# Expert-tile tables built with the tile on the partition, and token gathers started between metadata gathers

**Trace summary.** The page is one execution under the profiler, slowest core; times in us unless marked ns, Lnnn a source line. Parts: engine busy times, 40 slices in busy tenths (PEclk is TensorE's granted clock), DMA queues, the critical chain, the costliest instruction groups (busy, mean ns, idle before and its releaser), DMA issues.

```text
span 1293.7 us, 24085 instructions
## 1 busy us (share of the span) xinstructions
PE 1105.7 (85%) x6434; PEld 710.0 (55%) x6435; DVE 771.4 (60%) x1507; ACT 664.4 (51%) x1233; POOL 573.3 (44%) x726
## 2 busy tenths in 40 slices
PE   3388898998989989899888615999999999999996
PEld 1133343343433434334333314888888889888895
DVE  2266676675876767767664252556555555655654
ACT  1068777685876767777667102333333333333332
POOL 5104252534434344444433434555555555555552
PEclk9669998896998979989676557999999999999999
DMA  7649494773955839559565650253635262222220
GB/s 188 87 70 178 146 182 148 101 181 130 143 195 94 199 102 155 195 88 202 205 202 196 207 217 19 40 131 75 167 73 134 37 162 44 33 39 41 33 40 6
DMA packets 69278, 157.98 MB, mean 122 GB/s; under 512 B 12308, under 2 KB 30620, under 8 KB 66868
## 3 DMA queue, kind: packets, MB, share of 16 engines
q1 hardware_dynamic: 34020, 73.90, 29.5%
q0 software_dynamic: 33888, 77.94, 22.2%
q10 hardware_dynamic: 1296, 5.24, 1.1%
HBM read 79.98 MB, written 52.61 MB: 102 GB/s over the span
## 4 chain that ended last, share of the span: by engine, by line
PE 62%; ACT 13%; DVE 10%; issue 7%; DVEq 4%; DMA 3%; POOL 1%; SPq 0%; POOLq 0%; ACTq 0%
PE psMax L662 16%; PE psT L639 13%; PE psO L495 7%; PE psT L484 7%; ACT probs L706 5%; PE psMax L650 4%; PE psM L516 3%; ACT Qs L746 3%; DVE negmax L853 3%; PE psM L546 3%; PE psMax L470 2%; PE psM L530 2%; DMA Qs<-zrows 2%; ACT wsplit L755 2%; DVEq L1129 1%
## 5 line engine op out<-in xcount | busy, mean ns | idle before, releaser
L853 DVE TENSOR_REDUCE negmax<-psMax 128x2 f32<-128x1024 f32 x256 | 310.7, 1222 | 128.8 <-PE psMax L470 127.3
L706 ACT ACTIVATE probs<-psT 128x512 f32<-128x512 f32 x512 | 291.5, 599 | 86.0 <-PE psT L484 80.4
L484 PE MATMUL psT<-Qs,Ks 51*128 51x512 f32 x512 | 233.4, 520 | 43.6 <-ACT probs L706 31.9
L470 PE MATMUL psMax<-Ks,Qs 51*128 51x512 f32 x512 | 227.7, 523 | 22.0 <-DMA Qs<-zrows 18.2
L639 PE MATMUL psT<-Ws,XT 128*128 x852 | 229.9, 405 | 2.5 <-DVE XT L1133 1.3
L662 PE MATMUL psMax<-Ws,hT 128*128 x1704 | 218.1, 284 | 6.8 <-DVE hT L1145 6.8
L662 PEld LDWEIGHTS psMax<-Ws,hT 128*128 128x128 f32 x1704 | 205.3, 188 | 10.0 <-issue 10.0
L484 PEld LDWEIGHTS psT<-Qs,Ks 51*128 51x128 f32 x512 | 92.6, 207 | 187.3 <-ACT probs L706 139.6
L820 ACT CAST hT<-psMax 128x512 fp32r<-128x512 f32 x142 | 76.4, 590 | 226.2 <-PE psMax L650 226.2
L639 PEld LDWEIGHTS psT<-Ws,XT 128*128 128x128 f32 x852 | 151.4, 190 | 29.4 <-issue 3.1
L495 PE MATMUL psO<-probs,V 128*32 128x512 f32 x1024 | 159.3, 699 | 1.2 <-ACT probs L706 1.2
(11 more groups left out here) (162 smaller groups left out, 1306.0 us busy)
## 6 DMA issues: line engine op xcount, KB each, us to landing
wparts<-wsplit POOLq DMA_DIRECT2D x32, 1024.0 KB, 5.5
raw<-W POOLq DMA_DIRECT2D x32, 512.0 KB, 6.5
Ws<-wparts SPq DMA_DIRECT2D x16, 1024.0 KB
Ws<-wparts SPq DMA_DIRECT2D x32, 512.0 KB
Qs<-Qhi SPq DMA_DIRECT2D x32, 256.0 KB
Ks<-Khi SPq DMA_DIRECT2D x32, 256.0 KB
xA<-x SPq DMA_DIRECT2D x9, 512.0 KB, 5.9
cT<-ctxT SPq DMA_DIRECT2D x8, 512.0 KB
```

Of the source, the lines that this page charges most:

```text
L470: last = nc.tensor.matmul(psMax[:, 2 * (qt % 2) + par, :], Qs[rows, q, pair, qt * P:(qt + 1) * P].bitcast(F32R), Ks[rows, q, pair, :].bitc ...
L484: nc.tensor.matmul(psT[:, hh % 2, :], Ks[rows, q, 2 * g + hh // 2, kt * P:(kt + 1) * P].bitcast(F32R), Qs[rows, q, 2 * g + hh // 2, :].bit ...
L706: nc.scalar.activation(probs[:, j % 2, hh, :], psT[:, hh % 2, :], ACT.Exp, scale=SCALE).then_inc(exp_rd, 1)
L853: v.tensor_reduce(both[:, :, QT * (pair % 2) + qt], psMax[:, 2 * (qt % 2):2 * (qt % 2) + 2, :], AX, ALU.max, negate=True).then_inc(max_rd, 1)
```

**Starting point.**

| what | value |
|---|---|
| device time of the profiled execution | 1295.25 us |
| its span in the profile | 1293.7 us |
| TensorE matmul busy | 1105.7 us (85%) |
| VectorE busy | 771.4 us (60%) |
| ScalarE busy | 664.4 us (51%) |
| GpSimd busy | 573.3 us (44%) |
| mean granted clock of TensorE | 0.897 |
| chain that ended last | TensorE 62%, ScalarE 13%, VectorE 10%, issue 7%, DMA 3% |

**Computes.**

```python
x = x + xattn(layernorm(x), ctx)              # 8 batches x 512 tokens, 16 heads of 16
# mixture of experts on h = layernorm(x): 8 experts, 256 -> 1024 -> 256, capacity C = 2048
logits = h @ Wg
idx1, idx2 = best, second best expert of softmax(logits)
w1, w2 = gate1 / (gate1 + gate2), gate2 / (gate1 + gate2)
pos1 = rank of the token among the first choices of its expert
pos2 = off[expert] + rank among the second choices   # off: first choices of that expert
keep  = pos < C
ye = gelu(xe @ W1 + b1) @ W2 + b2             # for each expert, on its kept tokens
out = x + ye[idx1, pos1] * w1 * keep1 + ye[idx2, pos2] * w2 * keep2
```

**Modification.** The tables are built with the tile on the partition: the comparison of a tile's number with the bounds of the eight experts is [128 x 8] instead of [128 x 71 x 8], the sums over experts give one number for each partition, and three [128 x 128] arrays (table row, weight picked, expert) are then made along the free axis. TensorE transposes the three into `psM` and VectorE copies them into `rows_i`, `pick` and `expert_i`. At GpSimd the first gathers stand in the order meta 0, meta 1, tokens 0, meta 2, tokens 1, meta 3, tokens 2, meta 4, where it was meta 0 to 4 and then tokens 0 to 2. The steps of the tiles are not touched.

```diff
@@ -138,7 +138,7 @@
         rows_i = at("rows_i", [P, TILES + RING], I32)
         pick = at("pick", [P, TILES, 2])
         base = at("base", [P, 2, E])
-        tio = at("tio", [P, TILES])
+        tio = at("tio", [P, P])
         pio = at("pio", [P, 1])
         eio = at("eio", [P, E])
         ex = at("ex", [P, 10, E])
@@ -161,8 +161,9 @@
 
         wo_sb = at("wo_sb", [P, KD, D])
 
-        big = nc.alloc_sbuf_tensor_at("big", [P, 2, TILES, E], F32, offset=place[0])
-        tab = nc.alloc_sbuf_tensor_at("tab", [P, 10, TILES], F32, offset=place[0] + 4 * 2 * TILES * E)
+        tab = nc.alloc_sbuf_tensor_at("tab", [P, 5, P], F32, offset=place[0])
+        each = nc.alloc_sbuf_tensor_at("each", [P, 5, E], F32, offset=place[0] + 4 * 5 * P)
+        at_t = nc.alloc_sbuf_tensor_at("at_t", [P, 10], F32, offset=place[0] + 4 * 5 * P + 4 * 5 * E)
         oN = at("oN", [P, 2, T])
         oq = at("oq", [P, QT, D])
         npad = at("npad", [P, 2, QT, P])
@@ -272,6 +273,8 @@
         empty_st = sem("empty_st")
         zeroed = sem("zeroed")
         scat = sem("scat")
+        tab_done = sem("tab_done")
+        tab_tr = sem("tab_tr")
         tiles_done = sem("tiles_done")
         w_raw = [sem(f"w_raw{i}") for i in range(2)]
         w_hi = sem("w_hi")
@@ -610,6 +613,12 @@
                 job(NB, TAIL, name, 0)
 
 
+            pe.wait_ge(job_rd, number(NB, TAIL, "Pp") + 1)
+            pe.wait_ge(tab_done, 1)
+            for i, k in enumerate((0, 1, 3)):
+                last = nc.tensor.transpose(psM[:, i * P:(i + 1) * P], tab[:, k, :], ident[:, :])
+            last.then_inc(tab_tr, 1)
+
             def expert_of(t):
                 return pe.value_load(expert_i[0:1, bass.ds(t, 1)], min_val=0, max_val=E - 1)
 
@@ -1044,13 +1053,12 @@
                         gates(NB, part)
 
 
-            def e_(i):
-                return ex[:, i, :].unsqueeze(1).to_broadcast([P, TILES, E])
-
             dve.wait_ge(pv_mm, 16 * NB)
             dve.wait_ge(route, NB)
             dve.drain()
             v.tensor_tensor(ex[:, 0:2, :], count[:, :, :], base[:, :, :], ALU.subtract)
+            v.memset(ex[:, 6, :], 1.0)
+            v.memset(rows_i[:, TILES:TILES + RING], NREG * REGION)
             dve.drain()
             v.tensor_scalar(ex[:, 2, :], ex[:, 0, :], float(CAP), None, ALU.min)
             dve.drain()
@@ -1058,63 +1066,59 @@
             dve.drain()
             v.tensor_tensor(ex[:, 3, :], ex[:, 3, :], ex[:, 1, :], ALU.min)
             dve.drain()
-            v.tensor_tensor(ex[:, 4, :], ex[:, 2, :], ex[:, 3, :], ALU.add)
-            dve.drain()
-            v.tensor_scalar(nint[:, :], ex[:, 4, :], float(P - 1), None, ALU.add)
+            v.tensor_tensor(ex[:, 5, :], ex[:, 2, :], ex[:, 3, :], ALU.add)
+            dve.drain()
+            v.tensor_scalar(nint[:, :], ex[:, 5, :], float(P - 1), None, ALU.add)
             dve.drain()
             v.tensor_scalar(nint[:, :], nint[:, :], 7, None, ALU.arith_shift_right)
             dve.drain()
 
 
-            v.tensor_scalar(ex[:, 5, :], nint[:, :], 1.0, None, ALU.max)
-            v.memset(ex[:, 6, :], 1.0)
-            dve.drain()
-            v.tensor_tensor_scan(ex[:, 7, :], ex[:, 6, :], ex[:, 5, :], 0.0, ALU.mult, ALU.add)
-            dve.drain()
-            v.tensor_tensor(ex[:, 8, :], ex[:, 7, :], ex[:, 5, :], ALU.subtract)
-            dve.drain()
-            wide_t = tio[:, :].unsqueeze(2).to_broadcast([P, TILES, E])
-            v.tensor_tensor(big[:, 0, :, :], wide_t, e_(8), ALU.is_ge)
-            v.tensor_tensor(big[:, 1, :, :], wide_t, e_(7), ALU.is_ge)
-            dve.drain()
-
-            v.tensor_reduce(tab[:, 9, :], big[:, 1, :, :], AX, ALU.add)
-            v.tensor_tensor(big[:, 0, :, :], big[:, 0, :, :], big[:, 1, :, :], ALU.subtract)
+            v.tensor_scalar(ex[:, 4, :], nint[:, :], 1.0, None, ALU.max)
+            dve.drain()
+            v.tensor_tensor_scan(ex[:, 7, :], ex[:, 6, :], ex[:, 4, :], 0.0, ALU.mult, ALU.add)
+            dve.drain()
+            v.tensor_tensor(ex[:, 8, :], ex[:, 7, :], ex[:, 4, :], ALU.subtract)
+            v.tensor_scalar(each[:, 1, :], ex[:, 7, :], pio[:, :], None, ALU.is_le)
             v.tensor_scalar(after_i[:, :], ex[:, 7, :], 1.0, None, ALU.add)
             dve.drain()
-            v.tensor_scalar(expert_i[:, :], tab[:, 9, :], float(E - 1), None, ALU.min)
-            dve.drain()
-            for i, src in enumerate((e_(8), e_(2), e_(4))):
-                v.tensor_tensor(big[:, 1, :, :], big[:, 0, :, :], src, ALU.mult)
-                dve.drain()
-                v.tensor_reduce(tab[:, i, :], big[:, 1, :, :], AX, ALU.add)
-                dve.drain()
-            first, kept1, kept, which = (tab[:, i, :] for i in (0, 1, 2, 9))
-            v.tensor_tensor(tab[:, 4, :], tio[:, :], first, ALU.subtract)
-            dve.drain()
-            v.tensor_scalar(tab[:, 4, :], tab[:, 4, :], float(P), pio[:, :], ALU.mult, ALU.add)
-            dve.drain()
-            v.tensor_tensor(tab[:, 5, :], tab[:, 4, :], kept1, ALU.is_lt)
-            v.tensor_tensor(tab[:, 6, :], tab[:, 4, :], kept, ALU.is_lt)
-            v.tensor_scalar(tab[:, 7, :], kept1, -1.0, float(REGION), ALU.mult, ALU.add)
-            dve.drain()
-            v.tensor_scalar(tab[:, 8, :], tab[:, 5, :], -1.0, 1.0, ALU.mult, ALU.add)
-            v.tensor_copy(pick[:, :, 0], tab[:, 5, :])
-            dve.drain()
-            v.tensor_copy(pick[:, :, 1], tab[:, 8, :])
-            v.tensor_tensor(tab[:, 7, :], tab[:, 7, :], tab[:, 8, :], ALU.mult)
-            dve.drain()
-            v.tensor_tensor(tab[:, 4, :], tab[:, 4, :], tab[:, 7, :], ALU.add)
-            dve.drain()
-            v.scalar_tensor_tensor(out=tab[:, 4, :], in0=which, scalar=float(2 * REGION), in1=tab[:, 4, :],
-                                   op0=ALU.mult, op1=ALU.add)
-            dve.drain()
-            v.tensor_scalar(tab[:, 4, :], tab[:, 4, :], -float(NREG * REGION), None, ALU.add)
-            dve.drain()
-            v.tensor_tensor(tab[:, 4, :], tab[:, 4, :], tab[:, 6, :], ALU.mult)
-            dve.drain()
-            v.tensor_scalar(rows_i[:, 0:TILES], tab[:, 4, :], float(NREG * REGION), None, ALU.add)
-            v.memset(rows_i[:, TILES:TILES + RING], NREG * REGION)
+
+
+            v.tensor_scalar(each[:, 0, :], ex[:, 8, :], pio[:, :], None, ALU.is_le)
+            v.tensor_reduce(at_t[:, 0:1], each[:, 1, :], AX, ALU.add)
+            dve.drain()
+            v.tensor_tensor(each[:, 0, :], each[:, 0, :], each[:, 1, :], ALU.subtract)
+            v.tensor_scalar(at_t[:, 6:7], at_t[:, 0:1], float(2 * REGION), -float(NREG * REGION), ALU.mult, ALU.add)
+            v.tensor_scalar(at_t[:, 8:9], at_t[:, 0:1], float(E - 1), None, ALU.min)
+            dve.drain()
+            v.tensor_tensor(each[:, 2:5, :], ex[:, 2:9:3, :], each[:, 0, :].unsqueeze(1).to_broadcast([P, 3, E]), ALU.mult)
+            v.tensor_scalar(tab[:, 3, :], tio[:, :], 0.0, at_t[:, 8:9], ALU.mult, ALU.add)
+            dve.drain()
+            v.tensor_reduce(at_t[:, 1:4], each[:, 2:5, :], AX, ALU.add)
+            dve.drain()
+            kept1, kept, first = (at_t[:, i:i + 1] for i in (1, 2, 3))
+            v.tensor_scalar(at_t[:, 4:5], first, pio[:, :], -float(P), ALU.subtract, ALU.mult)
+            v.tensor_scalar(at_t[:, 5:6], kept1, -1.0, float(REGION), ALU.mult, ALU.add)
+            v.tensor_scalar(at_t[:, 7:8], kept1, -float(REGION), None, ALU.add)
+            dve.drain()
+            v.tensor_scalar(tab[:, 0, :], tio[:, :], at_t[:, 4:5], None, ALU.add)
+            dve.drain()
+            v.tensor_scalar(tab[:, 1, :], tab[:, 0, :], kept1, None, ALU.is_lt)
+            v.tensor_scalar(tab[:, 2, :], tab[:, 0, :], kept, None, ALU.is_lt)
+            dve.drain()
+            v.tensor_scalar(tab[:, 4, :], tab[:, 1, :], at_t[:, 7:8], at_t[:, 5:6], ALU.mult, ALU.add)
+            dve.drain()
+            v.tensor_tensor(tab[:, 0, :], tab[:, 0, :], tab[:, 4, :], ALU.add)
+            dve.drain()
+            v.scalar_tensor_tensor(out=tab[:, 0, :], in0=tab[:, 0, :], scalar=at_t[:, 6:7], in1=tab[:, 2, :],
+                                   op0=ALU.add, op1=ALU.mult)
+            dve.drain()
+            v.tensor_scalar(tab[:, 0, :], tab[:, 0, :], float(NREG * REGION), None, ALU.add).then_inc(tab_done, 1)
+            dve.wait_ge(tab_tr, 1)
+            v.tensor_copy(expert_i[:, :], psM[:, 2 * P:2 * P + TILES])
+            v.tensor_copy(rows_i[:, 0:TILES], psM[:, 0:TILES])
+            v.tensor_copy(pick[:, :, 0], psM[:, P:P + TILES])
+            v.tensor_scalar(pick[:, :, 1], psM[:, P:P + TILES], -1.0, 1.0, ALU.mult, ALU.add)
             dve.drain()
             v.tensor_copy(ex[:, 9, :], ex[:, 0, :]).then_inc(tiles_done, 1)
 
@@ -1290,7 +1294,7 @@
                    allow_small_or_imprecise_dtypes=True)
             g.iota(count[:, :, :], [[REGION, 2], [2 * REGION, E]], base=0, channel_multiplier=0,
                    allow_small_or_imprecise_dtypes=True)
```

(7 more changed lines are left out.)

**After the run.** The kernel now needs 0.62% less time.

The changed kernel took 1285.78 us, the median of 20 executions, against 1293.40 us for 20 of the kernel before; the medians lie 7.6 us apart. The measured ratio is 0.9938, with a 95% interval of 0.9921 to 0.9955: 8.0 us faster, between 5.8 and 10.2 us. The profiled execution took 1285.59 us and its span is 1284.1 us, against 1293.7 us before.

The account below looks back on a forecast made before the run. The prediction took TensorE to bound the tiles from the first transpose, after a serial chain in the gap before them. Tables 1.4 us plus gathers 5.9 us gave 1292.5 - 7.3 = 1285.2 us, range 1281.5 to 1289.0.

Parts of the forecast that it names:

- a serial chain through GpSimd's queue: Gap between routing and first expert tile: VectorE's tables, GpSimd's metadata gathers, first token gather; bringing tile 0 forward shifts the rest.
- one metadata gather in place of four: First gathers on GpSimd: only meta 1 lies between meta 0 and tokens 0, 3.3 us instead of 9.2, 5.9 us earlier.
- Nothing in the queue is given back: GpSimd's queue after tokens 0: tokens 1 comes 3.3 us later, before TensorE asks; the queue's total is unchanged.
- the feared 0.12 us more in each: Strongest opposite case: GpSimd's queue and TensorE in another phase, each of 71 steps waits longer, 8.5 us, giving about 1293.7 us.
- 7 us for the new chain: VectorE's tables after the last small operation: about 5 us operations, 1 transposes, 1 copies, against 12.6 us; ready near 770.
- so of 5.6 us only about 1.4 us count: Start of GpSimd's gathers: the new tables save 5.6 us, but waiting for the scatters leaves about 1.4 us of gain.
- The tables' term: The shorter tables' share of the forecast gain, ahead of GpSimd's first metadata gather: 1.4 us.
- the landing of the last scatter: End of GpSimd's wait before the gathers: last scatter issued at 771.32, landing some 2.4 us later, near 773.7.
- perhaps a little sooner: Landing of the last scatter, possibly ahead of 773.7 because VectorE is idle earlier; no size given.
- 1.4 + 5.9 = 7.3 us: Whole gain forecast in the gap before the first expert tile: tables 1.4 us plus gathers 5.9 us.

**Why the prediction was right, and where it was off by a term.**

**The main cause: the first token gather no longer stands behind five metadata gathers.** The prediction said that the gap between routing and the first expert tile is a serial chain through GpSimd's queue, and that one metadata gather in place of four between the first one and the token gather brings it 5.9 us forward. Measured: 3.30 us from the first metadata gather to the first token gather, where it was 9.18; 5.88 us. With the new order alone put into the old kernel the first tokens reached TensorE 5.96 us earlier and the kernel took 0.9971 of its time (0.9948 to 0.9993); with both halves of the change it took 0.9938 (0.9921 to 0.9955), 8.0 us less. The times alone would not rank the halves: with the new tables alone the ratio was 0.9976 (0.9956 to 0.9997), and both medians lie 5.1 us below the old one. The traces do: from the first of the last eight scatters (the indirect stores that finish the routing table) to the end of the span, the order alone gained 5.6 us and the tables alone 0.6 us.

**Nothing in the queue is given back.** The prediction said that the later metadata and token gathers still come before TensorE asks for them. In the changed kernel the second tokens' gather is issued at 778.14 us, and TensorE transposes them at 784.95, at the end of the first product. From TensorE's first transposes of hidden values, in the first expert tile, to the end of the span it is 495.8 us, against 495.5 before, and 495.4 to 497.1 us in the seven traces: the 71 tiles run as they did, and the feared 0.12 us more in each did not come.

**The tables are about 5 us shorter, and most of that is hidden.** The prediction estimated 7 us for the new chain from the last small operation of both kernels; it took 7.5 us (760.46 to 767.99). It also said that GpSimd would then wait for the last scatter. That is so: without the eight last scatters GpSimd began 3.4 us earlier (9.5 instead of 12.9 us after the routes), released by the tables, and with reductions added that made the tables ready 1.7 us later, and the scatters in place, it began no later (12.00 us after the first scatter, against 12.09).

**The step that was mis-sized: "so of 5.6 us only about 1.4 us count".** The tables' term was 2.16 us: GpSimd began 12.09 us after the first of the last eight scatters, where it had been 14.25. The prediction put the landing of the last scatter at 12.8 us, from the issue time in the old trace (10.43 us after the first) and 2.4 us to landing. Both parts were off, in opposite directions. The scatters were issued faster, the last one at 9.06 us, because the old tables had been stretching them: six of the eight had overlapped two-input VectorE operations of 128x568, some only by their edges, and four of those took 1.17 to 1.47 us instead of 0.97; the same four took the same times when the old tables were kept and only the order changed. With three such operations put back into the changed kernel one scatter took 1.35 us again and the last came at 9.61 us; with three reductions of the same length none from the third on took over 0.99 us. And the last scatter held GpSimd for 3.03 us from its issue rather than 2.4. The prediction had named the first effect ("perhaps a little sooner") and had given it no size.

The Trainium skill, "SBUF — State Buffer", section "Who interferes with whom", says that a VectorE operation with two SBUF inputs contends with GpSimd instructions that read SBUF, and that a reduction never does on this chip. The trace agrees in kind, if the issue of a scatter counts as such a read, since it takes its indices (`ridx`) from SBUF: beside two-input operations scatters took up to 1.47 us, beside reductions 0.96 to 0.99. The cost is not the same each time: one scatter that lay wholly within two-input operations took 1.01 us.

**The sum.** Predicted 1.4 + 5.9 = 7.3 us. By the traces it was 2.16 us for the tables and 5.88 for the order, less 0.47 us because the clock rose later in the first product, and less 0.36 us afterwards, which is no more than the traces differ among themselves: 7.2 us. That 7.2 stands so near to 7.3 is partly luck: the term of the tables was put 0.8 us too low, and 0.8 us of losses were left out. The forecast of 1285.2 us stands beside 1285.78 us measured; it started from 1292.5 us for the kernel before, which took 1293.4 us in 20 executions, so the measured drop is 7.6 us by the medians and 8.0 us by the ratio, and its interval of 5.8 to 10.2 us could not tell these terms apart.

**What stays open.** Between the two traces 2.36 us of the difference lie ahead of the first of those scatters, in the attention, whose code is the same. Among seven profiled executions of differing kernels the end of the last routes varied from 753.4 to 760.1 us, and all five with the new tables lie below the two with the old. The five also differ from the two in the granted clock: from 260 to 290 us it was 0.94 in both kernels with the old tables and 1.00 in all five with the new, and from 290 to 320 us 0.66 against 0.72 to 0.77. So part of the measured 8.0 us may be neither the order nor the length of the tables, but something that came with the new tables, such as the places of the arrays in SBUF. That was not tried; and since executions of the old kernel alone range from 1288.3 to 1301.2 us, one trace of each kernel does not exclude chance.

**What to carry to other kernels.**

When an engine stands at a gap, write down the one chain that leads to its first work and look in each queue on it for items that are only needed later: moving three metadata gathers behind the first token gather brought it 5.9 us forward, with no work removed. Price a shortened calculation by what else the next step waits for; here about 5 us of VectorE time came off and 2.2 us counted, since the scatters landed last. When the gain is well under 1% of the time, time the halves of a change apart and read the gap itself in their traces: here the two halves had equal medians, and only the traces told them apart. And before counting on the issue times of the old trace, see whether the work that is removed had been stretching them: 1.4 us of the 2.2 came that way.

**What the runs showed of the hardware that was not expected.**

- The issue of an indirect DMA on GpSimd takes 0.97 us (1.10 us for the first of the last eight scatters, in every kernel that has them), and 0.2 to 0.5 us more beside some, though not all, two-input float32 VectorE operations of 568 elements a partition, but not beside reductions of the same size. The effect also goes the other way: the chain of the tables took 10.10 and 9.80 us beside the scatters, in two kernels, and 9.25 us without them.
- With the new tables the last scatter held GpSimd between 2.90 and 3.64 us from the start of its issue, in four kernels, although gathers of the same rows land in 2.3 to 2.4 us.
- The granted clock rose later in the first product with the new tables, which are transposed on TensorE. In both the kernel before and the changed one it stood at 0.50 (1.2 GHz) ahead of the product, after more than 10 us in which TensorE did nothing or only transposed the first tokens, and went to 1.0 (2.4 GHz) while the product ran or just as it ended. The windows of 1 us in which it rose, first of the kernel before, whose product began at 790.10 us, then of the changed one, whose product began at 779.67 us (columns: window, its length, busy us of PE, PEld, DVE, ACT and POOL, granted clock, DMA share, GB/s):

```profile
794.00:795.00 1.00, 1.00 (x5) 0.72 (x5) 0.00 (x0) 0.00 (x0) 0.00 (x0) 0.80 0.00 0
```

```profile
785.00:786.00 1.00, 0.44 (x3) 0.18 (x1) 0.70 (x2) 0.51 (x2) 0.69 (x2) 0.92 0.10 1
```

  The 12 matmuls of that product took 5.01 us and 4.60 us in the two kernels with the old tables, and 5.40 to 5.48 us in the five with the new ones. Whether the three transposes, which end 10 to 19 us ahead of it, are the cause was not tried.
